# Expert gate and up with the weights stationary, and fewer input transfers

**Trace summary.** One profiled execution on the slowest core, in us unless ns is written; L12 is line 12 of the kernel. 1 busy time (PEld: TensorE's weight loads), 2 busy tenths in 40 slices (PEclk: granted clock), 3 DMA queues, 4 the chain that ended last, 5 costly groups with the idle time before them and its releaser, 6 DMA issues.

```text
span 379.4 us, 5298 instructions
## 1 busy us (share of the span) xinstructions
PE 290.2 (76%) x1228; PEld 194.8 (51%) x1229; DVE 171.4 (45%) x847; ACT 117.7 (31%) x408; POOL 55.5 (15%) x74
## 2 busy tenths in 40 slices
PE   4994666610028987835799999999999999999991
PEld 1773644510026674634446656656656656656661
DVE  3573888989996768349122212212212212212210
ACT  1473122238775237630122212212212212212210
POOL 8000000000000002202102112221212221211111
PEclk9798699965558899655799999999999999999998
DMA  8912989991000000050100117762816401192102
GB/s 197 214 47 82 123 266 268 421 407 64 1 1 3 0 0 1 2 167 13 36 14 14 17 28 256 262 219 39 332 28 246 141 16 26 14 320 54 14 2 27
DMA packets 21521, 41.52 MB, mean 109 GB/s; under 512 B 9353, under 2 KB 16873, under 8 KB 17969
## 3 DMA queue, kind: packets, MB, share of 16 engines
q1 hardware_dynamic: 14370, 36.01, 28.6%
q0 software_dynamic: 3072, 4.20, 6.8%
q10 hardware_dynamic: 4060, 1.10, 1.9%
HBM read 36.38 MB, written 4.91 MB: 109 GB/s over the span
## 4 chain that ended last, share of the span: by engine, by line
PE 39%; DVE 23%; issue 19%; DMA 10%; ACT 4%; POOL 3%; POOLq 0%; SPq 0%; ACTq 0%; DVEq 0%
PE bank L1307 15%; DMA out<-big,target 7%; PE bank L1333 6%; DVE cost L800 5%; PE bank L1169 5%; DVE reach L858 4%; PE bank L1208 3%; DVE cost L795 2%; POOL out L482 2%; PE bank L1133 2%; DVE shared L796 2%; DVE below L840 2%; PE bank L1323 2%; DVE reach L837 2%; ACT xT L611 1%
## 5 line engine op out<-in xcount | busy, mean ns | idle before, releaser
L1307 PE MATMUL bank<-weights,big 128*128 x256 | 116.7, 600 | 1.6 <-DVE big L1046 1.0
L1307 PEld LDWEIGHTS bank<-weights,big 128*128 128x128 f32 x256 | 49.1, 193 | 50.9 <-issue 49.4
L649 ACT ACTIVATE cost<-bank 128x512 f32<-128x512 f32 x32 | 19.1, 597 | 146.1 <-PE bank L1307 146.1
L1333 PE MATMUL bank<-weights,big 128*128 x256 | 60.7, 380 | 0.7 <-DVE big L1060 0.5
L1054 DVE TENSOR_TENSOR cost<-cost,bank 128x512 f32<-128x512 f32 x32 | 21.9, 683 | 63.7 <-ACT cost L649 63.7
L1333 PEld LDWEIGHTS bank<-weights,big 128*128 128x128 f32 x256 | 46.1, 190 | 6.2 <-issue 1.3
L1169 PE MATMUL bank<-attn_w,ident 128*128 128x256 f32 x58 | 18.5, 488 | 35.4 <-DVE reach L858 33.7
L1046 DVE TENSOR_SCALAR big<-bank,ln_w 128x128 f32<-128x128 f32 x32 | 11.7, 406 | 68.0 <-PE bank L1296 68.0
L1169 PEld LDWEIGHTS bank<-attn_w,ident 128*128 128x128 f32 x58 | 14.2, 251 | 38.4 <-issue 35.7
L464 POOL DMA_INDIRECT cost<-normed_rows,fetch x16 | 16.4, 1022 | 118.0 <-PE bank L1296 92.3
L482 POOL DMA_INDIRECT out<-big,target x16 | 25.3, 1583 | 55.4 <-DVE big L1060 55.4
(11 more groups left out here) (222 smaller groups left out, 389.6 us busy)
## 6 DMA issues: line engine op xcount, KB each, us to landing
weights<-gate_proj SPq DMA_DIRECT2D x8, 1024.0 KB, 5.0
weights<-up_proj SPq DMA_DIRECT2D x8, 1024.0 KB, 7.5
weights<-down_proj SPq DMA_DIRECT2D x8, 1024.0 KB, 9.8
shared<-ctx_t SPq DMA_DIRECT2D x7, 300.0 KB, 6.6
ctxn<-ctx_n SPq DMA_DIRECT2D x2, 1024.0 KB, 13.2
distance_rows<-turned SPq DMA_DIRECT2D x6, 143.8 KB
ctxn<-ctx_n SPq DMA_DIRECT2D x1, 840.0 KB, 18.4
xs<-x SPq DMA_DIRECT2D x1, 800.0 KB
```

The source lines that it names most:

```text
L649: nc.scalar.activation(act_g[:, q, :], bank[q][:, :], ACT.Silu).then_inc(s_silu, 1)
L1307: last = nc.tensor.matmul(bank[2 * k + q][:, :], tT[:, p, c, :], wflat[:, bass.ds(at + nc_o, 512)], start=(c == 0), stop=(c == HC - 1))
L1333: last = nc.tensor.matmul(bank[6][:, 0:H], hidT[:, q, f, :], wflat[:, bass.ds(at + o, H)], start=(q == 0 and f == 0), stop=(q == 1 and f = ...
```

**Old kernel.**

| what | before |
|---|---|
| median of 3 runs | 380.67 us |
| the profiled execution's own time | 381.17 us |
| its span | 379.4 us |
| TensorE busy (matmul) | 290.2 us (76%) |
| VectorE busy | 171.4 us (45%) |
| ScalarE busy | 117.7 us (31%) |
| GpSimd busy | 55.5 us (15%) |
| mean granted TensorE clock | 0.879 |
| moved by DMA | 41.52 MB |

**Reference program.**

```python
x = x + xattn(ctx_1024, layernorm(x))   # D = sqrt(aa + bb - 2ab), cumulative cost, path, sums of rows
h = x + attn(layernorm(...))            # x here is the normed x
t = layernorm(h)
logits = t @ gate_w.T                   # top 2 of 8 experts, softmax over the two
g = t @ gate_proj[e].T                  # 256 -> 1024
u = t @ up_proj[e].T
oe = (silu(g) * u) @ down_proj[e].T     # 1024 -> 256
out = h + sum_e comb[:, e] * oe
```

**Patch.** Gate and up are computed with a 128 by 128 block of weights stationary and the tile's 128 rows moving, so the result comes out with the hidden index on partitions, and the transposes and copies of the hidden rows are gone. Gate and up weights are fetched for each tile, in halves, into two buffers by ScalarE's queue; the down weights keep a ring, now of five. In the opening x is loaded as it lies in three transfers (batches 0 and 1, 2 and 3, 4 to 7), the context's batches 4 to 7 in one group of transfers, the x norms are turned in two halves, GpSimd's later fills wait for the first norm, and four filler matmuls are gone.

```diff
-RING = 3
+RING = 5
...
+        def load_x(queue, n):
+            b, size = LOADS[n]
+            queue.dma_start(xs[0:J, b:b + size, :], x[:, b:b + size, :]).then_inc(s_x[n], 16)
...
+        def load_gate_up(queue, e, p, q):
+            for k, proj in enumerate((gate_proj, up_proj)):
+                queue.dma_start(gate_up_w[:, p, k, :, q * 512:(q + 1) * 512],
+                                proj.rearrange("e p (c f) -> p e c f", c=HC)[:, e, :, q * 512:(q + 1) * 512]
+                                ).then_inc(s_gw[p][q], 16)
...
+            pool.wait_ge(s_norm, 2)
             pool.iota(bits[:, 4:5], pattern=[[0, 1]], base=0, channel_multiplier=1).then_inc(s_pool, 1)
...
-            def copy_hidden(n, q):
-                act.wait_ge(s_ht, n + 1)
-                if not isinstance(n, int) or n >= 2:
-                    act.wait_ge(s_down, n)
-                nc.scalar.activation(hidT[:, q, :, :], bank[4 + q][:, :].rearrange("p (f j) -> p f j", f=4),
-                                     ACT.Copy).then_inc(s_htc, 1)
+            def load_tile(t, p):
+                e = act.value_load(table[0:1, 0, bass.ds(t, 1)], min_val=0, max_val=NE - 1)
+                for q in range(2):
+                    if not isinstance(t, int) or t >= 2:
+                        act.wait_ge(s_gu, 2 * t - 3 + q)
+                    load_gate_up(act, bass.ds(e, 1), p, q)
...
             def tile(t, p):
                 with act.If(t < used):
+                    silu(2 * t, 0)
                     silu(2 * t + 1, 1)
-                    copy_hidden(2 * t, 0)
-                    with act.If(t + 1 < used):
-                        silu(2 * t + 2, 0)
-                    copy_hidden(2 * t + 1, 1)
+                    with act.If(t + 2 < used):
+                        load_tile(t + 2, p)
...
             moments(0)
             first_norm(0)
             moments(1)
             first_norm(1)
+            norms_by_column(0)
             add_halves(0)
             moments(2)
-            moments(3)
             first_norm(2)
             add_halves(1)
-            first_norm(3)
...
+            norms_by_row(0)
             square_out(0)
             square_out(1)
+            moments(3)
+            first_norm(3)
+            norms_by_column(4)
...
             turn_x(0)
-            stay_awake(4)
             dots(0)
             dots(1)
             turn_x(1)
+            turn_norms(0)
...
-                for k in range(2):
-                    for c in range(HC):
-                        nc_o = (k * HC + c) * F + q * 512
-                        last = nc.tensor.matmul(bank[2 * k + q][:, :], tT[:, p, c, :], wflat[:, bass.ds(at + nc_o, 512)],
-                                                start=(c == 0), stop=(c == HC - 1))
-                last.then_inc(s_gu, 1)
...
+                for k, ready in ((0, s_gate), (1, s_gu)):
+                    for f in range(4):
+                        for c in range(HC):
+                            o = (4 * q + f) * 128
+                            last = nc.tensor.matmul(bank[2 * k + q][:, f * ST:(f + 1) * ST], gate_up_w[:, p, k, c, o:o + 128],
+                                                    tT[:, p, c, :], start=(c == 0), stop=(c == HC - 1))
+                    last.then_inc(ready, 1)
...
+            def tile(t, p, loads, next_loads):
                 with pe.If(t < used):
-                    here = place_of(t)
-                    gate_up(2 * t + 1, 1, p, here)
+                    pe.wait_ge(s_in, t + 1)
+                    gate_up(2 * t, 0, p, loads)
+                    down(2 * t - 1, 1, t - 1, place_of(t - 1))
                     with pe.If(t + 1 < used):
-                        turn_in(t + 1, 1 - p, loads)
-                    turn_hidden(2 * t, 0)
-                    down(2 * t - 1, 1, t - 1, 1 - p, place_of(t - 1))
-                    with pe.If(t + 1 < used):
-                        first_half(t + 1, 1 - p)
-                    turn_hidden(2 * t + 1, 1)
-                    down(2 * t, 0, t, p, here)
+                        turn_in(t + 1, 1 - p, next_loads)
+                    gate_up(2 * t + 1, 1, p, loads)
+                    down(2 * t, 0, t, place_of(t))
```

More of the change, by code:

```diff
@@ L52 @@
 MT = -(-NB * J // ST)
-EW = 3 * HC * F
+GW = 2 * HC * F
+DW = FC * H
 def align_and_route(nc, x, ctx_t, ctx_n, ln, attn_t, gate_t, gate_proj, up_proj, down_proj, out):
@@ L67, in align_and_route @@
         normed = nc.dram_tensor("normed_rows", (NB * J, H), F32, kind="Internal").ap()
-        weights = sb("weights", [128, RING, EW])
+        weights = sb("weights", [128, 2 * GW + RING * DW])
         big = sb("big", [128, W, BR])
@@ L186, in by_rows, with parts, ctx_of @@
             return main, tail
-        ctx_rows = shared[:, :].rearrange("p (g k n) -> p g k n", g=PG, k=HC)
-        ctx_at = [by_rows(ctx_rows[:, g]) for g in range(PG)]
-        wflat = weights[:, :, :].rearrange("p r n -> p (r n)")
+        LOADS = [(0, 2), (2, 2), (4, 4)]
+        def parts(flat, n):
+            by_k = flat.rearrange("p (k n) -> p k n", k=HC)
+            main = by_k[:, :, 0:(NC - 1) * n * CR].rearrange("p k (c b r) -> p k c b r", c=NC - 1, b=n)
+            tail = by_k[:, :, (NC - 1) * n * CR:n * NI].rearrange("p k (b r) -> p k b r", b=n)
+            return by_k, main, tail
+        ctx_in = [parts(shared[:, HC * b * NI:HC * (b + n) * NI], n) for b, n in LOADS]
+        def ctx_of(g):
+            by_k, main, tail = ctx_in[min(g, 2)]
+            b = 2 * g - LOADS[min(g, 2)][0]
+            return main[:, :, :, b:b + 2, :], tail[:, :, b:b + 2, :]
+        ctx_at = [ctx_of(g) for g in range(PG)]
+        wflat = weights[:, :]
+        gate_up_w = wflat[:, 0:2 * GW].rearrange("p (s k c f) -> p s k c f", s=2, k=2, c=HC)
+        down_w = wflat[:, 2 * GW:2 * GW + RING * DW]
         xturn = wflat[:, 0:NB * HC * JT].rearrange("p (b k j) -> p b k j", b=NB, k=HC)
@@ L194, in align_and_route @@
         both_sq = wflat[:, 10240:10240 + PG * 2 * NI].rearrange("p (g k n) -> p g k n", g=PG, k=1)
+        ctx_sq_at = [by_rows(ctx_sq[:, g]) for g in range(PG)]
         sq_at = [by_rows(both_sq[:, g]) for g in range(PG)]
-        xp = ctxn[:, :, :, :].rearrange("p c b h -> p (c b h)")[:, 0:NB * H].rearrange("p (b h) -> p b h", b=NB)
         stage = turned[:, :, :].rearrange("p b n -> p (b n)")[:, 0:CN * NB * J].rearrange(
@@ L222, in align_and_route @@
         s_idle = sem("idle_ready")
-        s_x = [sem(f"turned_x_loaded{g}") for g in range(PG)]
-        s_xs = sem("x_loaded")
-        s_ct = [sem(f"ctx_t_loaded{g}") for g in range(PG)]
+        s_x = [sem(f"x_loaded{n}") for n in range(3)]
+        s_ct = [sem(f"ctx_t_loaded{n}") for n in range(3)]
         s_cn = [sem(f"ctx_n_loaded{c}") for c in range(CN)]
@@ L228, in align_and_route @@
         s_small = sem("small_loaded")
-        s_w = [sem(f"expert_loaded{i}") for i in range(RING)]
+        s_w = [sem(f"down_weights_loaded{i}") for i in range(RING)]
+        s_gw = [[sem(f"gate_up_weights_loaded{p}{q}") for q in range(2)] for p in range(2)]
         s_pool = sem("constants_ready")
@@ L277, in align_and_route @@
         s_sig = sem("gate_weights")
+        s_gate = sem("gate_ready")
         s_gu = sem("gate_up_ready")
@@ L305, in align_and_route, with load_ctx @@
         assert W % GC == 0 and GC == 3 and NP == KB * BR and WAYS * KB * NB == 128
[L307 to L324, removed]
+        def load_x(queue, n):
+            b, size = LOADS[n]
+            queue.dma_start(xs[0:J, b:b + size, :], x[:, b:b + size, :]).then_inc(s_x[n], 16)
+        def load_ctx(queue, n):
+            at = HC * NB * (NC - 1) * CR
+            b, size = LOADS[n]
+            main = ctx_t[:, 0:at].rearrange("p (c k b r) -> p c k b r", c=NC - 1, k=HC, b=NB)
+            tail = ctx_t[:, at:HC * NB * NI].rearrange("p (k b r) -> p k b r", k=HC, b=NB)
+            for k in range(HC):
+                queue.dma_start(ctx_in[n][1][:, k, :, :, :], main[:, :, k, b:b + size, :]).then_inc(s_ct[n], 16)
+            queue.dma_start(ctx_in[n][2][:, :, :, :], tail[:, :, b:b + size, :]).then_inc(s_ct[n], 16)
         def store_rows(queue, b, n, d):
@@ L336, in _ @@
             load_x(sp, 0)
[L337 to L340, removed]
+            load_ctx(sp, 0)
+            load_ctx(sp, 1)
+            load_x(sp, 2)
+            load_ctx(sp, 2)
             sp.dma_start(ln_w[:, :, :], ln).then_inc(s_small, 16)
@@ L364, in _, with load_down @@
                 sp.dma_start(ctxn[0:CROWS[c], c, :, :], ctx_n[c * 128:c * 128 + CROWS[c], :, :]).then_inc(s_cn[c], 16)
[L366 to L371, removed]
+            def load_down(e):
+                r = e % RING
+                sp.dma_start(down_w[:, r * DW:(r + 1) * DW], down_proj[e]).then_inc(s_w[r], 16)
+            for q in range(2):
+                load_gate_up(sp, slice(0, 1), 0, q)
             for e in range(RING):
-                load_expert(e)
+                load_down(e)
             for e in range(RING):
```

(174 more changed lines are left out.)

51 lines of the change are left out of this document (18 added, 33 removed).

**Effect.** The kernel now needs 4.0% less time.

The changed kernel took 365.89 us, the median of 4 runs (364.88 to 367.14), against 381.15 us for the kernel before beside it: a ratio of 0.960, 95% interval 0.956 to 0.964. The profiled execution took 365.95 us, with a span of 364.2 us and a mean granted TensorE clock of 0.89.

The account below looks back on a forecast made before the run. The prediction took TensorE to bound the expert tiles. From 380.7 us it took 11.5 for the tiles, 3 for the opening and 1 for the last tile, giving 365 us, 8 times in 10 between 358 and 374.

Parts of the forecast that it names:

- The transposes: Expert tiles: two sets of transposes of the hidden rows leave TensorE's chain, saving 0.88 us a tile, 14 us in 16.
- Gate and up: Expert tiles: 32 pieces of 128 columns a half at 0.11 us, 3.5 us a half, losing 0.1 to 0.2 us a tile.
- The net step: From one expert tile to the next: net 0.7 us a tile saved, 11.5 us in all.
- The feared price of 0.19 us a piece: Expert tiles: weight loads don't hide, 0.19 us each; half tile 6.1 us, kernel near 450 us; chance of slower 0.10.
- The doubled weight traffic: Expert tiles: 2 MB of weights a tile want about 7 us and should hide within about 12 us.
- A shorter last tile: End of the expert stage: the last tile gets shorter, saving 1 us.
- The opening: Distances at the start: first norm and half the norms by column come sooner, TensorE's products remain; 3 us saved.

**Why the prediction was right.**

The main cause: the gate and up products now come out turned, so eight transposes a tile left the program of TensorE, which binds the expert stage. With the transposes alone put back, read by nobody, the kernel took 378.96 us instead of 365.89: 13.1 us, against a gain of 15.3 in all. That is the gross saving: with them back, one tile took 11.709 us against 11.415 in the kernel before, so the products of 128 columns cost 0.29 us a tile. Over 16 tiles that is 4.7 us, which the two ends of the tile stage (3.2 us) and the stretch ahead of it (2.6 us) more than pay. With the new tiles and the old opening the kernel took 366.54 us.

The forecast of 365 us was met within a microsecond, but not all of its terms were:

- The transposes were priced at 0.88 us a tile. Right: putting them back lengthened the step from one tile to the next by 0.84 us (10.866 to 11.709).
- Gate and up were to cost 0.11 us for each piece of 128 columns, a loss of 0.1 to 0.2 us a tile. Nearly: 0.112 us a piece, 3.57 us a half against 3.43, so 0.28 us a tile. The forecast's "2,048 columns a half, in 32 pieces of 128 columns" doesn't add up as written (32 times 128 is 4,096): the program has 16 such products a half, and the trace shows two instructions for each, so 32 at 0.11 us is right for the time. The net step was 0.55 us shorter (11.415 to 10.866) where 0.7 was said, so 16 tiles gave 8.8 us and not 11.5. The feared price of 0.19 us a piece is the duration of one weight-load record; in a row these loads follow each other every 0.11 us. The Trainium skill ("TensorE: Matmul & The Clock Gate", section "LDWEIGHTS (loading the stationary operand)") puts a load at its columns over 1.2, in ns; by that an estimate for 128 columns is 107 ns. The 112 ns of this trace lie 5% above it, though the trace doesn't tell whether load or product sets the pace.
- The doubled weight traffic was to hide, at about 7 us of loading a tile. Right: the transfers landed 5.8 and 7.1 us after their issue (medians), and TensorE waited 1.0 us ahead of gate and up in the whole run, with DMA busy 0.73 of the stage.
- A shorter last tile was put at 1 us. Too small: 12.0 us were saved from the first tile's input to the end, so beside the 8.8 of 16 tiles the two ends gave 3.2. In the one trace of the kernel before, gate and up of the first tile took 8.57 us at a mean clock of 0.81, against 6.86 at the later pace, and in the last tile transposes, copies and down products stood one behind the other (read by starts; start, us, engine, line, operation):

```profile
185.31 8.74 PE L1307 MATMUL bank<-weights,big 128*128 x16 [1.02 <-DVE big L1046]
193.88 0.38 PE L1296 MATMUL bank<-ident,cost 128*128 128x128 f32 x2
...
366.37 0.60 PE L1323 MATMUL bank<-ident,cost 128*128 128x128 f32 x4
367.50 4.10 PE L1333 MATMUL bank<-weights,big 128*128 x16 [0.54 <-DVE big L1060]
```

- The opening, put at 3 us. This is the step that failed: "I count 3 us for the opening". The first norm and half of the norms by column did come earlier, by 2.5 and 4.2 us, but ScalarE's new order had the square roots of two batches ahead of a copy that TensorE needed, and TensorE stood still for 2.47 us and then ran at a mean granted clock of 0.66 for five microseconds. The recurrence started at 39.10, 39.32 and 40.71 us in three traces with that opening, at 38.93 and 39.24 with the old one. With only that copy moved ahead of the square roots it started at 36.13, and the kernel took 363.69 us. So the 3 us were there, and one line of order held them back.
- The stretch from VectorE's matching of rows to slots to the first tile's input, left out of the sum, got 2.6 us shorter (11.17 to 8.60), and made up for most of the opening. With TensorE's old wait for the routing tables put back ahead of the first tile it took 10.25 us, with a gap of 0.78 us and a low clock, while the kernel's time stayed at 365.94 us. All four traces without that wait needed 8.6 us, the two with it 10.25 and 11.17; how the 2.6 us divide between wait and clock stays open.

So the mechanism of the tiles was right, but that the total came out within a microsecond is in part luck: the tiles' step gave 2.7 us less than forecast and the opening some 3 us less, while the ends gave 2.2 us more and the stretch ahead of the tiles 2.6 that the forecast had left out. In the profiled trace a further 2.4 us came from a higher clock in code that the change left alone, against 1.8 lost in its opening. The forecast's core, that TensorE's program is the length of the expert stage and that transposes cost there what the rows of the trace give them, is what the runs showed.

**What to carry to other kernels.**

Where a product's result has to be turned for the next product, look whether the weights can be the stationary operand instead: the same columns flow, and the transposes and their copies leave. The price is one weight load per 128 columns, which the pace of existing 128-column transposes already shows: here 0.84 us a tile gained against 0.29 paid. When a shared in-order engine feeds the binding one, ask of each reordered instruction what stands ahead of it and who waits behind; earlier inputs are worth nothing if a copy then queues behind work that isn't needed yet.

**What the runs showed of the hardware that was not expected.**

- The busy share of matmuls says little: in the stage of the tiles TensorE's matmuls were busy throughout before and after (171.56 of 171.60 us, 157.60 of 157.60), while weight loads rose from 106.39 to 150.77 us. The Trainium skill ("Perfetto Trace Analysis", section "Identifying the Most-Contended Engine") says that matmul busy time is no good measure of how close TensorE is to its peak, and to take the share of peak FLOPs and the share of weight loads instead. Here the weight-load share went from 62% to 96% of the stretch. The trace agrees that matmul busy time tells nothing, but TensorE bound the stage at 62% as well as at 96%.
- The granted clock at the same place differs between traces of kernels that are the same up to there: the first products of batches 0 and 1 took 5.58 us in the kernel after (granted clock 0.50, the level of 1.2 GHz throughout) and 4.53 with the transposes put back (0.62), though the two don't differ before the tiles. The 48 products on the path's rows took 10.62 us in one trace (1.00, the level of 2.4 GHz) and 12.01 to 12.30 in five others. A difference of a microsecond in one trace of a stretch with idle gaps isn't an effect of the change until a second trace has it.
